# Self-attention beside a projection: the small products of a slot in one place, its five projection steps in one run

### Which function is being tuned?

```python
# self-attention, for each batch and head
scores = jnp.einsum('bqhd,bkhd->bhqk', q, k) * scale
scores = jnp.where(causal[None, None], scores + bias[None], -jnp.inf)
probs = jax.nn.softmax(scores, axis=-1)
attn = jnp.einsum('bhqk,bkhd->bqhd', probs, v).reshape(B, S, D)
# cross-attention, its projections of the context
key = k @ w_k.T
value = v @ w_v.T
```

### Which lines change?

The `mix` of a slot moves from behind the fourth projection step to right behind the scores, and `turn_p` stands right behind `mix`. Then four projection steps, the `turn` of the slots that have one, and the fifth step follow. The instructions and their waits are otherwise the same. In slots without a `turn` the five steps stand next to each other.

```diff
@@ -1190,20 +1190,18 @@
             def body(at, first, last):
                 for g in range(GROUPS):
                     scores(at, g, last)
-                    for n in range(2):
-                        project(at, g * STEPS + n, first)
+                    if g > TURN_LAG:
+                        mix(at, g - TURN_LAG - 1)
+                    elif not first:
+                        mix(at - 1, g + GROUPS - TURN_LAG - 1)
                     if g >= TURN_LAG:
                         turn_p(at, g - TURN_LAG)
                     elif not first:
                         turn_p(at - 1, g + GROUPS - TURN_LAG)
-                    for n in range(2, 4):
+                    for n in range(4):
                         project(at, g * STEPS + n, first)
                     if g in TURNS and not last:
                         turn(at + 1, TURNS.index(g), part_of(at, GROUPS, g))
-                    if g > TURN_LAG:
-                        mix(at, g - TURN_LAG - 1)
-                    elif not first:
-                        mix(at - 1, g + GROUPS - TURN_LAG - 1)
                     for n in range(4, STEPS):
                         project(at, g * STEPS + n, first)
 
```

### Where does the old version spend its time?

How to read it: one execution, slowest core, us unless ns; L and a number is a source line. 1 busy time by engine, 2 the same in 40 slices (tenths; PEclk the granted TensorE clock), 3 DMA queues, 4 the chain that set the end, 5 groups by cost and what they waited for, 6 DMA issues and landing times. The chain is left out here.

```text
span 2398.6 us, 42998 instructions
## 1 busy us (share of the span) xinstructions
PE 2296.1 (96%) x15597; PEld 1757.3 (73%) x15597; DVE 1484.0 (62%) x3724; ACT 1175.4 (49%) x3108; POOL 877.5 (37%) x890
## 2 busy tenths in 40 slices
PE   7999999989999999989999889999999969999998
PEld 6888888878888888868888667888788834444444
DVE  6987874335655666453232288898888745555554
ACT  4444444426555555641111189888988722222221
POOL 3666763214333333300000067655656512222221
PEclk9999999999999999989999979999999989999999
DMA  6766665673444444454343564545545380111110
GB/s 250 242 237 255 243 233 205 232 243 130 152 152 149 146 148 149 143 181 127 93 132 88 124 180 108 129 116 148 148 115 129 103 334 27 45 45 45 45 44 36
DMA packets 196563, 350.70 MB, mean 146 GB/s; under 512 B 85565, under 2 KB 133489, under 8 KB 193169
## 3 DMA queue, kind: packets, MB, share of 16 engines
q1 hardware_dynamic: 191824, 330.09, 43.5%
q10 hardware_dynamic: 4529, 17.85, 2.0%
HBM read 235.04 MB, written 112.86 MB: 145 GB/s over the span
## 5 line engine op out<-in xcount | busy, mean ns | idle before, releaser
L1636 ACT ACTIVATE x_prob<-x_prob,x_least 112x375 f32<-112x375 f32 x512 | 309.3, 607 | 45.8 <-DVE x_least L1717 44.5
L1697 POOL TENSOR_TENSOR x_prob<-x_prob,x_inverse 112x375 f32<-112x375 f32 x128 | 110.2, 861 | 558.8 <-DVE x_inverse L1722 558.8
L1717 DVE CUSTOM_DVE_ANT_0 x_prob<-x_score,x_hide 112x375 f32<-112x375 f32 x512 | 272.6, 543 | 42.7 <-issue 39.2
L1843 PEld LDWEIGHTS x_turned_p<-x_ident,x_prob 112*125 112x125 f32 x1536 | 245.5, 192 | 53.0 <-issue 9.1
L138 PE MATMUL a_acc<-a_w_high,a_x_high 128*128 128x512 f32 x672 | 267.2, 398 | 6.4 <-DVE a_w_rest L214 6.4
L959 ACT ACTIVATE s_prob<-s_biased,s_least 112x112 f32<-112x112 f32 x512 | 193.2, 379 | 155.1 <-DVE s_least L1066 152.5
L1843 PE MATMUL x_turned_p<-x_ident,x_prob 112*125 112x112 f32 x1536 | 253.9, 275 | 13.5 <-ACT x_probT L1630 7.3
L140 PE MATMUL a_acc<-a_w_high,a_x_rest 128*128 128x512 f32 x672 | 262.7, 391 | 0.0
L139 PE MATMUL a_acc<-a_w_rest,a_x_high 128*128 128x512 f32 x672 | 262.2, 390 | 0.0
L1024 POOL TENSOR_TENSOR s_scaled<-s_prob,s_inverse 112x448 f32<-112x448 f32 x128 | 136.4, 1065 | 307.1 <-PE s_turned_p L1149 254.6
L2126 POOL TENSOR_TENSOR f_h<-f_gated,f_upped 128x512 f32<-128x512 f32 x84 | 98.8, 1177 | 363.4 <-ACT f_gated L2108 362.0
(11 more groups left out here) (176 smaller groups left out, 5679.0 us busy)
## 6 DMA issues: line engine op xcount, KB each, us to landing
s_ctx<-in_ctxT SPq DMA_DIRECT2D x16, 1504.0 KB, 6.7
i_raw<-in_w_inner SPq DMA_DIRECT2D x22, 1024.0 KB, 8.0
x_q<-cross_q SPq DMA_DIRECT2D x96, 224.0 KB, 5.1
x_k<-cross_kT SPq DMA_DIRECT2D x96, 188.0 KB, 3.4
a_xin<-x_T SPq DMA_DIRECT2D x28, 512.0 KB, 4.2
cross_kT<-s_k2T SPq DMA_DIRECT2D x16, 752.0 KB
ffn_gate_up<-i_result ACTq DMA_DIRECT2D x22, 512.0 KB, 5.4
i_raw<-in_w_down SPq DMA_DIRECT2D x8, 1408.0 KB, 7.9
```

The source lines that it names most:

```text
L1636: act.activation(tile, tile, ACT.Exp, bias=least[u % RING][:, j:j + 1], scale=-1.0, accum_out=total[u % RING][:, j:j + 1]).then_inc(exp_do ...
L1717: dve.tensor_tensor_reduce(out=prob[u % RING][:, j, :], in0=score[h % SCORES][0:S, 0:S2], in1=hide[:, :], scale=-SCALE, scalar=-NEG, op0=A ...
L1843: ins = pe.transpose(turned_p[bank][0:SC, c, 0:S], prob[u % RING][:, j, c * SC:(c + 1) * SC], ident[0:S, 0:S])
```

### How long did it take before?

| | before |
|---|---|
| time, median of 3 runs | 2399.39 us |
| the profiled execution's own time | 2400.39 us |
| its span | 2398.6 us |
| TensorE matmul busy | 2296.1 us (96%) |
| VectorE busy | 1484.0 us (62%) |
| ScalarE busy | 1175.4 us (49%) |
| GpSimd busy | 877.5 us (37%) |

### What happened to the run time?

Change in run time: +1.3%.

The kernel after took 2429.55 us (median of 4 runs, 2428.28 to 2432.31), the kernel before in the same comparison 2398.65 us (2397.38 to 2399.81): a ratio of 1.0133, 95% interval 1.0118 to 1.0149, about 31 us slower.

The account below looks back on a forecast made before the run. TensorE was taken to bound the kernel in this stage. 0.8 + 1.35 - 0.6 = 1.55 us lost a batch, over 14 to 16 batches 22 to 25 us, gave 2422 us, range 2403 to 2440.

Parts of the forecast that it names:

- the mix of slot 4 waits for VectorE: Slot 4's mix, moved behind the scores, waits for VectorE's copy: 1.35 us idle TensorE in all batches but first and last.
- The scores behind a turn: Scores wait for VectorE's copy of the turn out of shared PSUM: 0.2 us lost in four slots, 0.8 us a batch.
- the 0.1 us that it counted as regained there: In slots with a turn, the moved mix regains only 0.1 us between turn and next scores, waiting to about 1.25 us.
- The gain from fewer breaks: In four plain slots, three breaks go, 0.3 us, half given back by new seams: 0.6 us gained a batch.
- the new seams: Steps between small products now standing together: estimated to give back half of the 0.3 us of three breaks.
- The other side that the prediction named: Seams cost nothing, VectorE's copies come earlier: breaks' 0.3 us in 128 slots less about 1 us waits a batch; faster 0.09.

### Why was the prediction right in direction and near in its sum, and what it left out?

It said slower, 2422 us within 2403 to 2440 us; 2429.55 us was measured. A batch is handled in eight slots, 0 to 7; slots 1, 3, 5 and 6 have a turn. Figures per batch are those of the fourteen full batches, 2 to 15 of 16.

**The main cause was named rightly: the mix of slot 4 waits for VectorE.** The prediction put that mix about 1.7 us behind the start of slot 3's turn and the end of VectorE's copy of the earlier mix 3.05 us behind it, 1.35 us of idle TensorE. After the change the wait was 1.37 us, in 15 waits 20.2 us. That this one wait, with the half clock behind it, is enough for most of the loss is shown: in the kernel before, with this one mix moved and nothing else, the time rose from 2399.06 to 2426.23 us, 27 us, against 31 us for the whole change. With that mix alone put back, the changed kernel fell from 2429.55 to 2408.04 us; with slots 4 and 5 in the old order it took 2397.38 us, no slower than before.

**The term that was missing is the clock.** The prediction counted the wait as idle time and nothing more. After it, in eight of fourteen full batches, TensorE ran for some 3.3 us at a granted clock of 0.50 (1.2 of 2.4 GHz); such a batch took 33.3 us instead of 31.8 us, together an estimated 12 us (8 x 1.5). With the same mix moved in the kernel before, and the wait filled with matmuls whose results nobody reads, the clock behind the wait stayed at 1.00 and the time was 2417.32 us instead of 2426.23 us. The page "TensorE: Matmul & The Clock Gate" of the Trainium skill (Part 1) names these two levels, the lower for an idle engine and the higher for a busy one. The rows of 0.50 and 1.00 agree with the levels; the 0.50 came behind the idle time and stood while TensorE was busy (3.30 of 3.30 us). The same page of the Trainium skill, section "Loop structure matters more than you think", says of a loop whose next matmuls follow immediately that VectorE's copy out of PSUM does not break the engine's warmth. This kernel is no such loop: the mix had to wait 1.37 us for the copy, and the granted clock fell in eight of fourteen batches.

**The scores behind a turn were sized nearly right.** The turn and the scores share a PSUM tile, so the scores wait until VectorE has copied the turn out. The prediction said that one projection step no longer covers VectorE's copy of the turn and that a slot with a turn loses 0.2 us, 0.8 us a batch. Measured: 0.11, 0.30, 0.27 and 0.28 us, 0.96 us a batch. From the start of the turn to the scores it was 1.35 us before and after alike, where the prediction had 1.25 us after, so the 0.1 us that it counted as regained there did not come. With the turn one projection step earlier these waits fell from 25.2 to 0.9 us, and the kernel took 2400.71 us.

**The gain from fewer breaks was undersized.** A break is a switch of TensorE between the small products and the projection, a seam the step from one small product to the next. The prediction let the new seams give back half of the 0.3 us of three breaks. Slots 0, 2 and 7 became 0.24 to 0.26 us shorter, not 0.15 us, so the seams cost little. In a slot without a turn of the kernel after, TensorE's timeline runs through them:

```profile
955.76 0.46 PE L1141 MATMUL s_score<-s_kT,s_qT 32*112 32x112 f32 x8
956.16 0.40 PE L1161 MATMUL s_mixed<-s_probT,s_qkv 112*32 112x112 f32 x8
956.49 0.60 PE L1149 MATMUL s_turned_p<-s_ident,s_scaled 112*112 112x112 f32 x4
956.85 0.42 PE L138 MATMUL s_kv_acc<-s_ctx_parts,kv_w_high 128*128 128x376 f32 x1
```

The mix follows the scores after 0.40 us, as the projection did before; only the turned probabilities take 0.36 us to the next matmul, where it had been 0.32 us.

**The sum.** Without the half clock a batch lost 1.39 us: 0.96 us in slots with a turn and 1.18 us in slot 4, less 0.75 us in slots 0, 2 and 7. The prediction had 1.55 us. Over 14 full batches that is 19.5 us, with 12 us of half clock 31 us; the first and last batch nearly cancel (0.9 us longer, 1.7 us shorter). So the time came near the forecast partly by luck: the missing clock cost 12 us more than was counted, and the undersized gain gave about 4 us of it back (0.3 us in each of 14 batches).

**The other side that the prediction named came half true.** It was 2377 us, if the new seams cost nothing and VectorE's copies came early enough to leave about 1 us of waits a batch. The seams did cost little; the copies came no earlier, since their chain still starts at the turn: the copy of the earlier mix ended 3.05 us behind the turn of slot 3, before and after. A faster kernel needs the waits taken out by other means. With the mix of slot 4 behind the fourth step and the turn behind the third, the kernel took 2387.52 us, 11.5 us faster than before; 8.6 us of waits for ScalarE's copy of turned probabilities in slot 5 were still in it, which the prediction had not seen, since in the changed kernel the wait of slot 4 hides them (0.5 us there).

### What carries over to other kernels?

When work on a full engine is put together to save breaks, ask of each piece that moves up what it waits for, and when that ends counted from the same release: a buffer freed by an engine that starts its chain of copies late is a wait, however idle that engine is on average (VectorE was busy for 62% of the span). Price idle time of TensorE with the clock behind it, and look at the granted clock in stretches of a few microseconds, since the mean over the whole span (0.981 before, 0.977 after) hardly shows it. A wait that is removed may uncover the next one of the same chain, so move the pieces of all slots that the chain reaches.

### What did the runs show of the hardware that was not expected?

After an idle time of 1.37 us TensorE was granted half its clock for about 3.3 us, in eight of fourteen batches; with twelve matmuls put into that wait it fell in none. The same wait had this result in only two of fourteen batches of the profiled execution where the turn stood one step earlier. What decides between the batches was not tried, but it does not look like chance: with the one mix moved in the kernel before, the clock fell in batch 2 and then in every second batch from 3 to 15, and with the turn earlier in batches 6 and 11. Batches with the same work and the same wait differ, so the moment at which the wait falls may decide; that is not shown. Shorter idle times did not have this result: with the mix of slot 4 put back, waits of 0.44 and 0.56 us in every full batch left the clock at 1.00.

Going from the scores (tiles of 32 rows) straight to the mix (tiles of 32 columns) and on to the turned probabilities cost TensorE hardly a break: about 0.04 us, from the turned probabilities to the next matmul (0.36 us instead of 0.32 us). Going from the projection's full tiles to the scores or the mix costs about 0.1 us (0.21 us from one start to the next instead of 0.12 us), and as much behind them (0.23 us from the first projection matmul to the second instead of 0.11 us).
